# First layer's protein stream: the aggregation of a group's statistics moves behind the statistics of the next group

## The chip, the core and the metric

The kernel runs on one core of a Trainium2 chip. The metric is device time of one execution in microseconds (us). Before the change three runs took 2255.53, 2242.32 and 2259.24 us, median 2255.53. The trace that is read below is of a fourth, profiled execution of 2254.67 us, whose span from the first to the last instruction is 2252.9 us.

The engines are TensorE (PE, with its weight loads as PEld), VectorE (DVE), ScalarE (ACT), GpSimd (POOL) and SyncE (SP, which issues the transfers). They run side by side, each through its own instructions in order, and meet only at semaphores.

## The reference, cut to what matters

The program is two layers over a pair tensor `x` of 256 x 64 tokens with 128 channels. Each layer has a convolution-like pair update and a feed-forward part (a mixture of experts in the first, a recurrence in the second). The change touches the first layer's pair update, and there the branch of `protein_pair`, a tensor of 256 x 256 x 128:

```python
def _ln(x, w):
    m = jnp.mean(x, axis=-1, keepdims=True)
    v = jnp.mean((x - m) ** 2, axis=-1, keepdims=True)
    return (x - m) * jax.lax.rsqrt(v + EPS) * w
...
pp = _ln(protein_pair, ln_w)
...
pp = jax.nn.sigmoid(pp @ gw2) * (pp @ w2 + b2)        # 256 x 256 x 64
...
block1 = jnp.einsum('bikc,bkjc->bijc', pp, ab1)
```

So each of the 65,536 rows of `protein_pair` is normed over its 128 channels, projected to 64 gates and 64 values, gated, and the result multiplied channel by channel with `ab1`. The compound branch (64 x 64 rows) does the same with other weights before it.

## The kernel before, in words

`protein_sums` (L764) handles the rows in four quarters of 128 x 128 rows, each quarter in 32 groups. A group is G = 4 tiles of 128 rows (128 x 4 x 128 elements, 256 KB): 128 groups in all. The work of one group n, by engine, is this.

- SP (`PairStream.load`, L622): one transfer of 256 KB into `stage`, which has four places. The transfer of group n waits until the transposes of group n - 4 are done.
- DVE (`Norm.stats`, L314 to L321): four `bn_stats` (L316) give the statistics of the four tiles into `st`, which has two places; then a wait for those four (`stat`), and four `bn_aggr` (L321) that turn them into mean and variance (`mv`, four places) and signal `agg`.
- POOL (`Norm.rstd`, L335 to L352): waits for `agg`, adds epsilon (L341), negates the mean (L346), raises to the power -1/2 (L349), multiplies the two (L352), and signals `shifted`.
- ACT (`Norm.apply_act`, L375): waits for `shifted` and norms three of the four tiles.
- DVE (`Norm.apply`, L367): norms the fourth tile.
- PE (`Norm.turn`, L388): waits for both, transposes the four tiles into PSUM. Its end is what SP waits for.
- ACT (`Norm.keep_raised`, L403): copies the transposed tiles to SBUF.
- PE (`PairStream.project`, L643): projects them.
- ACT (`PairStream.squash`, L649): the sigmoid of the gates.
- DVE (`PairStream.gate`, L653): multiplies gates and values into the quarter's buffer.

`engine_loop` (L26) sets the order of each engine by lags: in step t an engine does each stage for group t minus its lag, in the order in which the stages are listed. DVE's list is stats (lag 0, with the aggregation in it), apply (1), gate (4), add_blocks (42). ACT's list is apply_act (0), keep (1), squash (2). PE's is turn (0), project (1), block_products (36). POOL's is rstd (0). All four order their work by these lags alone; nothing is planned at run time. PE's block products (L841) of a quarter run in the first 22 steps of a quarter, a quarter and four steps later; there are three per step. DVE's add_blocks (L852) adds their sums in 8 of every 32 steps.

The lags make one dependence across the engines that is not in any single line. In step t ACT does apply_act of group t, keep of t - 1 and squash of t - 2, in this order. So the sigmoid of group t - 2 stands on ACT behind apply_act of group t, which waits for POOL's numbers of group t, which wait for DVE's aggregation of group t. And DVE's gate of group t - 2 waits for that sigmoid.

Of the kernel before, what the change touches and what calls it, by code (L numbers as in the profile page):

```python
# [16 lines left out]
NP_, NC_, E, C = 256, 64, 128, 64  # L17
# [6 lines left out]
EPS_LN = 1e-5  # L24
# [4 lines left out]
def engine_loop(eng, total, unroll, stages, peel=0):  # L29

    lag = max(l for _, l in stages)
    head = min(total, -(-max(lag, peel) // unroll) * unroll)

    for t in range(head):
        for stage, l in stages:
            if t >= l:
                stage(t - l, (t - l) % unroll)
    if total > head:
        with eng.Fori(head // unroll, total // unroll) as i:
            for u in range(unroll):  # L40
                for stage, l in stages:
                    stage(i * unroll + (u - l), (u - l) % unroll)
    for t in range(total, total + lag):
        for stage, l in stages:
            if 0 <= t - l < total:
                stage(t - l, (t - l) % unroll)

class Flow:

    def __init__(self, chip, name, depth=0):  # L50
        self.sem, self.depth = chip.sem(name), depth
# [155 lines left out]
def col(chip, name, k=0, lo=0, hi=P):  # L207
    c = COL[name] + k
    return chip.cols[lo:hi, c:c + 1]
# [63 lines left out]

class Norm:

    def __init__(self, chip, carve, eps, banks, depth=2, zn=None, width=E, by_act=0, by_pool=False, by_root=False):
        self.by_act, self.by_pool, self.by_root = by_act, by_pool, by_root
        if by_root:
            self.root, self.rooted = carve(depth, G), Flow(chip, "norm_rooted")
        if by_pool:  # L280
            self.minus, self.raised = carve(depth, G), Flow(chip, "norm_raised")
        self.chip, self.banks, self.depth = chip, banks, depth
        self.gain = 1.0 if len(eps) == 1 else 1.0 + eps[1]
        self.lift = col(chip, {(EPS_LN,): "eps_ln", (EPS_LNC, EPS_LN): "eps_twice"}[eps])
        self.eps = eps[0] * (eps[1] if len(eps) > 1 else 1.0)
        self.width = width
        self.st = carve(2, G, 6)
        self.mv = carve(depth, G, 2)
        self.r = carve(depth, G)
        self.var, self.shift = carve(depth, G), carve(depth, G)  # L290
        self.shifted, self.applied_act = Flow(chip, "norm_shifted"), Flow(chip, "applied_act", depth)
        self.mhalf = carve(G)
        self.zn = carve(depth, G, width) if zn is None else zn
        self.zt = carve(2, G * P)
        self.stat, self.scaled = Flow(chip, "stat"), Flow(chip, "scaled")
        self.agg = Flow(chip, "agg")
        self.half, self.links, self.paced = chip.sem("half"), chip.sem("links"), chip.sem("paced")
        self.applied = Flow(chip, "applied")
        self.turned = Flow(chip, "turned", depth)
        self.kept = Flow(chip, "kept", len(set(banks)))  # L300
# [11 lines left out]
            self.applied_act.open(act)  # L312

    def stats(self, dve, src, n, u):  # L314
        for t in range(G):
            last = dve.bn_stats(self.st[:, u % 2, t, :], src[:, t, :])  # L316
        self.stat.done(last)
        self.stat.ready(dve, n)
        dve.sem_inc(self.paced, 1)
        for t in range(G):  # L320
            last = dve.bn_aggr(self.mv[:, u, t, :], self.st[:, u % 2, t, :])  # L321
        if self.by_pool or self.by_root:
            self.agg.done(last)
            return
        last.then_inc(self.links, 1)
        dve.wait_ge(self.links, n + 1)
        self.agg.done(dve.scalar_tensor_tensor(self.var[:, u, :], self.mv[:, u, :, 1], self.gain,
                                               self.lift.to_broadcast([P, G]), ALU.mult, ALU.add))
# [273 lines left out]
class PairStream:  # L602

    def __init__(self, chip, carve, carve_lin, gate_w, lin_w, lin_b, g, b=None, scratch=None):
        self.chip = chip
        self.stage = carve(4, G, E)
        self.norm = Norm(chip, carve, (EPS_LN,), banks=(0, 1), depth=4, zn=self.stage, by_act=3, by_pool=True)
        self.lin = Linear(chip, carve_lin, "w", [gate_w, lin_w], [(None, C), (lin_b, C)], g, b, bank=2,
                          scratch=scratch)
        self.sg = carve(2, G, C)  # L610
        self.arrived = [chip.sem(f"arrived{u}") for u in range(4)]
        self.projected = Flow(chip, "projected", 2)
        self.squashed = Flow(chip, "squashed")
        self.gated = Flow(chip, "gated", 2)
# [52 lines left out]
def compound_sums(nc, chip, tag, par, raw_pairs, cp_in=None):  # L667

    carve = Carve(chip.work)
# [3 lines left out]
    with chip.phase(f"{tag}_compound"):  # L673
        if raw_pairs:
            moved = chip.sem("moved")
        else:
            (gate_w, _), (lin_w, lin_b) = par["gates"][0], par["lins"][0]
            stream = PairStream(chip, carve, Carve(chip.small), gate_w, lin_w, lin_b, par["ln_w"])
# [8 lines left out]
        def move(eng, copy, h):  # L687

            j = slice(h * NC_ // 2, (h + 1) * NC_ // 2)
            eng.wait_ge(cp_in, 16 * 2 * 8)  # L690
            copy(cp[:, j, :], raw_compound(chip)[:, j, :]).then_inc(moved, 1)

        with nc.Block() as block:
            @block.sync
            def _(sp):
                if raw_pairs:
                    return
                stream.lin.load(sp)

                def load(n, u):  # L700
                    src = cpv[bass.ds(n * G, G), :, :].rearrange("j k e -> k j e")
                    stream.load(sp, [(0, src), (NC_, src)], n, u)
                engine_loop(sp, groups, 4, [(load, 0)])
# [19 lines left out]
            @block.vector  # L723
            def _(dve):
                if not raw_pairs:
                    stream.gated.open(dve)
                    stream.lin.fold(dve)
                else:
                    move(dve, dve.tensor_copy, 0)
                ab_kept.open(dve)  # L730

                if not raw_pairs:
                    def gate(n, u):
                        stream.gate(dve, cp[:, bass.ds(n * G, G), :], n, u)
                    engine_loop(dve, groups, 4, [(lambda n, u: stream.stats(dve, n, u), 0),
                                                 (lambda n, u: stream.apply(dve, n, u), 1), (gate, 4)])
                for c8 in range(C // 8):
                    for q in range(2):
                        ab_turned.ready(dve, 2 * c8 + q)
                        if c8 >= 2 and q == 0:  # L740
                            summed.ready(dve, (c8 - 2) * 2 + 1)
                        ab_kept.done(dve.tensor_copy(ab2t[:, c8 % 2, 4 * q:4 * q + 4, :].rearrange("p c i -> p (c i)"),
                                                     chip.bank(4 + q)))
# [54 lines left out]
ADD_LAG = 42  # L798

def protein_sums(nc, chip, tag, par, raw_pairs, chunk_in=None):  # L800
# [7 lines left out]
    with chip.phase(f"{tag}_protein"):  # L808
# [6 lines left out]
        else:  # L815
# [3 lines left out]
            stream = PairStream(chip, small, small, gate_w, lin_w, lin_b, par["ln_w"], scratch=scratch)  # L819
# [11 lines left out]
        def dest(n):  # L831
            i = (n % per_chunk) * G
            return by_channel(n // per_chunk)[:, :, i:i + G].rearrange("p c i -> p i c")
# [32 lines left out]
        with nc.Block() as block:  # L866
# [25 lines left out]
            @block.vector  # L892
            def _(dve):
                summed.open(dve)
                if raw_pairs:
                    with dve.Fori(0, ICS) as ic:
                        for kc in range(ICS):
                            for c8 in range(C // 8):
                                accumulate(dve, ic, (ic * 2 + kc) * 8 + c8, c8)
                    return  # L900
                stream.gated.open(dve)
                stream.lin.fold(dve)

                def gate(n, u):
                    blocked.free(dve, n // per_chunk * 8 + 7)
                    stream.gate(dve, dest(n), n, u)

                def add_blocks(n, u):
                    q, r = n // per_chunk, n % per_chunk
                    if r in last_of:  # L910
                        accumulate(dve, q // ICS, q * 8 + last_of.index(r), last_of.index(r))
                engine_loop(dve, quarters * per_chunk, 4,
                            [(lambda n, u: stream.stats(dve, n, u), 0), (lambda n, u: stream.apply(dve, n, u), 1),
                             (gate, 4), (add_blocks, ADD_LAG)],
                            peel=quarters * per_chunk)

            @block.scalar
# [1213 lines left out]
```

## Time and profile before

| | us |
|---|---|
| three runs | 2255.53, 2242.32, 2259.24 |
| profiled execution | 2254.67 |
| its span | 2252.9 |
| DVE busy | 1463.0 (65%) |
| PE busy | 1768.2 (78%) |
| ACT busy | 1255.6 (56%) |
| POOL busy | 1185.7 (53%) |

The page of the profile gives busy shares over the whole program, which is a sequence of stages with different limits. The protein stream of the first layer is one stage of it, from about 204 us to about 501 us, so what a change in it does has to be read from that stretch. The views used are the table of busy time by stretch, the instructions in order of time, and the list of waits.

### The profile page before, as it was taken

How to read it: one execution, taken by the hardware profiler on the slowest of the kernel's cores; microseconds unless marked ns; L12 is line 12 of the kernel's file. 1: busy time of each engine (PE TensorE's matmuls, PEld its weight loads, DVE VectorE, ACT ScalarE, POOL GpSimd, SP SyncE). 2: the span in 40 equal slices, each digit the busy share in tenths (PEclk: the TensorE clock that was granted, in tenths of full speed). 3: DMA queues.
4: the chain of work that ended last, by engine and by line, in shares of the span. 5: the costliest groups of instructions: out<-in, count | busy, mean ns of one | idle time of the engine just before them, and what ended most of it. 6: DMA issues, size and time to landing. Idle time of an engine off the chain costs nothing. (4 is left out here: it accounts for less than half of the span.)

```text
span 2252.9 us, 48349 instructions
## 1 busy us (share of the span) xinstructions
PE 1768.2 (78%) x11055; PEld 1519.2 (67%) x11055; DVE 1463.0 (65%) x6046; ACT 1255.6 (56%) x3198; POOL 1185.7 (53%) x1844
## 2 busy tenths in 40 slices
PE   6967798896655540899999998477866579999995
PEld 5956688884443340799999998345864357878884
DVE  6965899966876651344444443798238977777776
ACT  5765999953443320556656655344446656655554
POOL 5865777740577777355555555788546520002220
PEclk9989999985555555899999999688986879999998
DMA  4021444422222144322222221773752100000004
GB/s 155 0 76 50 126 121 122 122 62 67 67 81 81 53 137 91 83 75 74 75 78 75 76 77 36 228 224 112 147 123 61 51 1 0 0 0 0 0 0 150
DMA packets 247581, 177.99 MB, mean 79 GB/s; under 512 B 93415, under 2 KB 213541, under 8 KB 247468
## 3 DMA queue, kind: packets, MB, share of 16 engines
q1 hardware_dynamic: 230060, 142.71, 23.6%
q0 software_dynamic: 17408, 34.00, 4.6%
q8 instruction: 43, 0.70, 0.1%
q14 instruction: 70, 0.57, 0.1%
HBM read 123.76 MB, written 54.97 MB: 79 GB/s over the span
## 5 line engine op out<-in xcount | busy, mean ns | idle before, releaser
L1597 POOL DMA_INDIRECT choices<-y,small x288 | 286.1, 993 | 220.5 <-ACT y L1627 150.2
L1279 POOL DMA_INDIRECT sorted_tokens<-work x256 | 249.6, 975 | 138.2 <-issue 77.5
L1660 PEld LDWEIGHTS banks<-w,hidden 128*128 128x128 f32 x2304 | 268.1, 192 | 5.5
L1660 PE MATMUL banks<-w,hidden 128*128 128x128 f32 x2304 | 268.5, 275 | 0.0
L1710 PEld LDWEIGHTS banks<-small 128*128 128x128 f32 x1536 | 193.2, 191 | 62.1 <-issue 32.2
L1710 PE MATMUL banks<-small 128*128 128x128 f32 x1536 | 225.3, 283 | 11.8 <-ACT small L1744 8.6
L1791 POOL COPY work_again<-small 128x128 f32 x128 | 38.3, 299 | 349.5 <-DVE small L1774 349.5
L388 PE MATMUL banks<-ident,small 128*128 128x128 f32 x640 | 119.6, 305 | 121.7 <-ACT small L375 77.4
L1701 PE MATMUL banks<-ab_tiles,small 128*128 (+1 forms) x768 | 210.2, 384 | 1.0 <-DVE small L1974 1.0
L1627 ACT ACTIVATE y<-y,small 128x128 f32<-128x128 f32 x288 | 92.3, 391 | 196.3 <-DVE y L1568 196.3
L375 ACT ACTIVATE small<-small 128x128 f32<-128x128 f32 x384 | 161.7, 483 | 32.4 <-POOL small L352 31.2
L388 PEld LDWEIGHTS banks<-ident,small 128*128 128x128 f32 x640 | 77.7, 158 | 149.7 <-issue 67.9
L1621 ACT ACTIVATE hidden<-banks,ab_tiles 128x512 f32<-128x512 f32 x288 | 174.3, 684 | 0.3 <-PE banks L1649 0.2
L1568 DVE TENSOR_TENSOR y<-banks,ab_tiles 128x512 f32<-128x512 f32 x72 | 49.8, 692 | 186.7 <-PE banks L1660 183.8
L349 POOL TENSOR_TENSOR small<-small 128x4 f32<-128x4 f32 x160 | 165.9, 1037 | 0.0
L1746 ACT ACTIVATE small<-small 128x128 f32<-128x128 f32 x256 | 79.2, 309 | 142.8 <-DVE small L1765 142.8
L643 PE MATMUL banks<-small 128*128 128x128 f32 x1024 | 142.6, 283 | 0.0
L1701 PEld LDWEIGHTS banks<-ab_tiles,small 128*128 128x128 f32 x768 | 127.9, 193 | 9.2 <-DVE small L1974 2.2
L388 PE MATMUL banks<-ident,work 128*128 128x128 f32 x320 | 66.6, 346 | 82.0 <-ACT work L375 61.9
L643 PEld LDWEIGHTS banks<-small 128*128 128x128 f32 x1024 | 124.7, 192 | 4.3 <-issue 0.2
L1649 PE MATMUL banks<-z_hi,w_hi 128*128 128x512 f32 x288 | 119.0, 413 | 0.0
L403 ACT ACTIVATE small<-banks 128x512 f32<-128x512 f32 (+1 forms) x192 | 97.3, 507 | 38.0 <-PE banks L388 37.9
(267 smaller groups left out, 4562.7 us busy)
## 6 DMA issues: line engine op xcount, KB each, us to landing
small<-L_conv_protein_pair SPq DMA_DIRECT2D x128, 256.0 KB
rows<-sorted_tokens SPq DMA_DIRECT2D x72, 262.0 KB, 2.8
ab_tiles<-choices SPq DMA_DIRECT2D x32, 512.0 KB, 3.9
work_again<-L_conv_protein_pair SPq DMA_DIRECT2D x32, 512.0 KB, 7.5
x_tiles<-x SPq DMA_DIRECT2D x32, 256.0 KB, 3.7
work<-x SPq DMA_DIRECT2D x32, 256.0 KB, 2.8
after_mixture<-x_tiles SPq DMA_DIRECT2D x32, 256.0 KB, 2.2
work_again<-after_mixture SPq DMA_DIRECT2D x32, 256.0 KB, 2.7
```

The costliest lines, as they stand in the source:

```text
L349: self.scaled.done(pool.tensor_tensor(self.r[:, u, :], self.var[:, u, :], self.mhalf, ALU.pow))
L375: last = act.activation(self.zn[:, u, t, :], src[:, t, :], ACT.Identity, bias=self.shift[:, u, t:t + 1], scale=self.r[:, u, t:t + 1])
L388: last = pe.transpose(self.chip.banks[:, self.banks[u % 2], k * P:(k + 1) * P], src, self.chip.ident[:, :])
L403: self.kept.done(act.activation(out, self.chip.banks[:, self.banks[u % 2], 0:cols], ACT.Identity, bias=1.0))
L643: last = pe.matmul(out[:, t * P:(t + 1) * P], self.norm.zt[:, u % 2, t * P:(t + 1) * P], self.lin.w, start=True, stop=True)
L1279: pool.indirect_dma_start(out=self.sorted, out_offset=bass.IndirectOffsetOnAxis(ap=where[:, u // BATCH, u % BATCH * G + t, k:k + 1], axis= ...
L1597: pool.indirect_dma_start(out=self.out, out_offset=bass.IndirectOffsetOnAxis(ap=where[:, u, t:t + 1], axis=0), in_=y[:, u % 4, t, :], in_o ...
L1621: bent.done(act.activation(hidden[:, u % 2, h, :], chip.bank(h), ACT.Gelu, bias=bias[:, u % 4, h:h + 1]))
L1649: last = pe.matmul(chip.bank(h), w1[a][:, u % 2, h * P:(h + 1) * P], z[b][:, u % 2, :], start=n == 0, stop=n == 2)
L1660: last = pe.matmul(out[:, t * P:(t + 1) * P], hidden[:, u % 2, h, t * P:(t + 1) * P], w2[:, u % 2, h * P:(h + 1) * P], start=h == 0 and t ...
L1701: pe.matmul(cell.sums(par, g), cell.u_w[:, g, :], x, start=g != 1, stop=True, skip_group_check=True)
L1710: last = pe.matmul(cell.sums(par, g)[:, s, :], cell.v_w[:, g, :], cell.h[:, 1 - par, s, :], start=False, stop=True, skip_group_check=True)
```

## The change

Three things are changed in the protein stream, and one in the compound stream.

1. `Norm.stats` ends after the four `bn_stats`; the wait and the four `bn_aggr` are a stage of their own, `gather`.
2. In the protein stream's DVE list gather has lag 1, and apply goes from lag 1 to lag 2. Gate stays at 4, add_blocks at 42. The lists of ACT, PE, POOL and SP are as before.
3. From group 2 on, `bn_stats` of a group also waits for the aggregation of two groups before, since `st` has two places. It is DVE's wait on its own work.
4. The compound stream uses the same class and calls gather with lag 0, right behind stats: its order is as before, with the added wait in two groups.

```diff
     def stats(self, dve, src, n, u):
+        if self.split and isinstance(n, int) and n >= 2:
+            self.agg.ready(dve, n - 2)
+            dve.sem_inc(self.paced, 1)
         for t in range(G):
             last = dve.bn_stats(self.st[:, u % 2, t, :], src[:, t, :])
         self.stat.done(last)
+        if not self.split:
+            self.gather(dve, n, u)
+
+    def gather(self, dve, n, u):
         self.stat.ready(dve, n)
         dve.sem_inc(self.paced, 1)
         for t in range(G):
...
-        self.norm = Norm(chip, carve, (EPS_LN,), banks=(0, 1), depth=4, zn=self.stage, by_act=3, by_pool=True)
+        self.norm = Norm(chip, carve, (EPS_LN,), banks=(0, 1), depth=4, zn=self.stage, by_act=3, by_pool=True,
+                         split=True)
...
                     engine_loop(dve, groups, 4, [(lambda n, u: stream.stats(dve, n, u), 0),
+                                                 (lambda n, u: stream.norm.gather(dve, n, u), 0),
                                                  (lambda n, u: stream.apply(dve, n, u), 1), (gate, 4)])
...
                 engine_loop(dve, quarters * per_chunk, 4,
-                            [(lambda n, u: stream.stats(dve, n, u), 0), (lambda n, u: stream.apply(dve, n, u), 1),
-                             (gate, 4), (add_blocks, ADD_LAG)],
+                            [(lambda n, u: stream.stats(dve, n, u), 0),
+                             (lambda n, u: stream.norm.gather(dve, n, u), 1),
+                             (lambda n, u: stream.apply(dve, n, u), 2), (gate, 4), (add_blocks, ADD_LAG)],
                             peel=quarters * per_chunk)
```

How it moves DVE's instructions shows at the start of the protein stage. `BN_STATS` is the four statistics (one row for the first, which carries the wait, and one for the other three), `BN_AGGR` the aggregation, `TENSOR_SCALAR` the norm of the fourth tile. Before, DVE, from group 0:

```order
L316 BN_STATS small<-small 128x6 [waits l0_protein_arrived0]
L316 BN_STATS small<-small 128x6 x3
L321 BN_AGGR small<-small 128x2 [waits l0_protein_stat]
L321 BN_AGGR small<-small 128x2 x3
L316 BN_STATS small<-small 128x6 [waits l0_protein_arrived1]
L316 BN_STATS small<-small 128x6 x3
L321 BN_AGGR small<-small 128x2 [waits l0_protein_stat]
L321 BN_AGGR small<-small 128x2 x3
L367 TENSOR_SCALAR small<-small 128x128 [waits l0_protein_turned,l0_protein_scaled]
```

The same place now:

```order
L321 BN_STATS small<-small 128x6 [waits l0_protein_arrived0]
L321 BN_STATS small<-small 128x6 x3
L321 BN_STATS small<-small 128x6 [waits l0_protein_arrived1]
L321 BN_STATS small<-small 128x6 x3
L330 BN_AGGR small<-small 128x2 [waits l0_protein_stat]
L330 BN_AGGR small<-small 128x2 x3
L321 BN_STATS small<-small 128x6 [waits l0_protein_arrived2,l0_protein_agg]
L321 BN_STATS small<-small 128x6 x3
L330 BN_AGGR small<-small 128x2 [waits l0_protein_stat]
L330 BN_AGGR small<-small 128x2 x3
L376 TENSOR_SCALAR small<-small 128x128 [waits l0_protein_turned,l0_protein_scaled]
```

The aggregation of group 0 now stands behind the statistics of group 1, that of group 1 behind the statistics of group 2, and the norm of group 0 one step later than before.

Further on, one step of DVE's loop reads the same but for the added wait. The rows of the first step with a gate (`TENSOR_TENSOR`, L653 before, L663 now) and what follows, as they stand now:

```order
L376 TENSOR_SCALAR small<-small 128x128 [waits l0_protein_turned,l0_protein_scaled]
L663 TENSOR_TENSOR work<-small,banks 128x4x64 [waits l0_protein_squashed,l0_protein_blocked]
L321 BN_STATS small<-small 128x6 [waits l0_protein_arrived1,l0_protein_agg]
L321 BN_STATS small<-small 128x6 x3
L330 BN_AGGR small<-small 128x2 [waits l0_protein_stat]
```

The groups behind these rows are others: the gate is of group 0, the statistics that follow are of group 5, and the aggregation is of group 4, where it was of group 5.

On ACT every row stands where it stood. Its first steps in this stage, `L384` norming the three tiles, `L412` the copy, `L659` the sigmoid:

```order
L412 ACTIVATE small<-banks 128x512 [waits l0_protein_turned,l0_protein_projected]
L384 ACTIVATE small<-small 128x128 [waits l0_protein_turned,l0_protein_norm_shifted]
L384 ACTIVATE small<-small 128x128 x2
L412 ACTIVATE small<-banks 128x512 [waits l0_protein_turned,l0_protein_projected]
L659 ACTIVATE small<-banks 128x256 [waits l0_protein_projected]
```

The sigmoid (of group 0) still stands behind the three tiles of group 2, which wait for `norm_shifted` of group 2.

## Rows read from the trace of the kernel before

**Rows 1.** Table by stretch: busy us per engine, PE clock, DMA share, GB/s.

```profile
204.00:483.00 279.00, 234.84 (x1893) 216.77 (x1894) 251.63 (x1300) 250.94 (x633) 207.01 (x512) 0.98 0.42 121
```

**Rows 2.** Instructions in time, 350 to 357 us: start, us, engine, line, operation, [idle before].

```profile
350.32 0.38 DVE L321 BATCH_NORM_AGGREGATE small<-small 128x2 f32<-128x6 f32 x4
...
350.85 0.20 POOL L341 TENSOR_TENSOR small<-small,cols 128x4 f32<-128x4 f32 x1 [0.26 <-DVE small L321]
...
351.27 0.85 DVE L316 BATCH_NORM_STATS2 small<-small 128x6 f32<-128x128 f32 x4
...
352.26 0.38 DVE L321 BATCH_NORM_AGGREGATE small<-small 128x2 f32<-128x6 f32 x4
...
352.34 0.20 POOL L352 TENSOR_TENSOR small<-small 128x4 f32<-128x4 f32 x1
...
352.56 0.32 DVE L367 TENSOR_SCALAR small<-small 128x128 f32<-128x128 f32 x1
352.57 1.26 ACT L375 ACTIVATE small<-small 128x128 f32<-128x128 f32 x3
352.79 0.60 DVE L653 TENSOR_TENSOR work<-small,banks 128x256 f32<-128x256 f32 x1
...
353.23 0.85 DVE L316 BATCH_NORM_STATS2 small<-small 128x6 f32<-128x128 f32 x4
353.74 0.58 ACT L403 ACTIVATE small<-banks 128x512 f32<-128x512 f32 x1
...
354.22 0.36 ACT L649 ACTIVATE small<-banks 128x256 f32<-128x256 f32 x1
...
354.75 0.60 DVE L653 TENSOR_TENSOR work<-small,banks 128x256 f32<-128x256 f32 x1
```

**Rows 3.** Instructions in time, 483 to 500 us, where DVE waits for ACT.

```profile
484.60 0.36 ACT L649 ACTIVATE small<-banks 128x256 f32<-128x256 f32 x1
...
485.06 0.60 DVE L653 TENSOR_TENSOR work<-small,banks 128x256 f32<-128x256 f32 x1 [1.34 <-ACT small L649]
```

**Rows 4.** Waits of the protein stage: us in total, times, longest us.

```profile
DVE small L316 <- DMA small<-L_conv_protein_pair: 3.8, 13, 0.5
```

**Rows 5.** Line L316: count, min/median/max ns of one, first and last start.

```profile
L316 DVE BATCH_NORM_STATS2 small<-small x512: 259/276/296, 204.7 to 480.3; 128x6 f32<-128x128 f32 x171
```

**Rows 6.** DVE in time, 400 to 406 us, a step with add_blocks.

```profile
404.68 0.59 DVE L653 TENSOR_TENSOR work<-small,banks 128x256 f32<-128x256 f32 x1
405.12 0.68 DVE L852 TENSOR_TENSOR ab_tiles<-banks,ab_tiles 128x512 f32<-128x512 f32 x1
405.71 0.48 DVE L316 BATCH_NORM_STATS2 small<-small 128x6 f32<-128x128 f32 x2
```

**Rows 7.** First gate of the stage, and that of group 123.

```profile
215.20 0.60 DVE L653 TENSOR_TENSOR work<-small,banks 128x256 f32<-128x256 f32 x1
...
481.21 0.59 DVE L653 TENSOR_TENSOR work<-small,banks 128x256 f32<-128x256 f32 x1
```

**Rows 8.** DVE in time, 1760 to 1775 us, second layer: statistics behind a met wait.

```profile
1772.76 0.66 DVE L1029 TENSOR_TENSOR x_tiles<-banks,x_tiles 128x512 f32 x1
1773.34 0.86 DVE L316 BATCH_NORM_STATS2 work_again<-x_tiles 128x6 f32 x4
```

**Rows 9.** Transposes of one group, and DVE at the data of its place.

```profile
351.95 0.42 PEld L388 LDWEIGHTS banks<-ident,small 128*128 128x128 f32 x4 [1.23 <-issue]
351.98 0.63 PE L388 MATMUL banks<-ident,small 128*128 128x128 f32 x4 [1.07 <-issue]
...
355.57 0.87 DVE L316 BATCH_NORM_STATS2 small<-small 128x6 f32<-128x128 f32 x4 [0.22 <-DMA small<-L_conv_protein_pair]
```

**Rows 10.** Transposes and projection at the start, 204 to 222 us, at half clock.

```profile
211.00 1.09 PE L388 MATMUL banks<-ident,small 128*128 128x128 f32 x4 [0.42 <-issue]
...
211.88 1.69 PE L643 MATMUL banks<-small 128*128 128x128 f32 x8
```

**Rows 11.** Table by stretch again: second layer's projection; the last block products.

```profile
1440.00:1540.00 100.00, 71.89 (x276) 50.79 (x276) 93.16 (x345) 49.15 (x115) 89.61 (x139) 0.85 0.81 228
490.00:500.00 10.00, 10.00 (x49) 10.00 (x48) 2.07 (x3) 0.00 (x0) 0.00 (x0) 0.50 0.00 0
```

More of the change, by code:

```diff
@@ L274, with __init__ @@
 class Norm:
-    def __init__(self, chip, carve, eps, banks, depth=2, zn=None, width=E, by_act=0, by_pool=False, by_root=False):
+    def __init__(self, chip, carve, eps, banks, depth=2, zn=None, width=E, by_act=0, by_pool=False, by_root=False,
+                 split=False):
         self.by_act, self.by_pool, self.by_root = by_act, by_pool, by_root
+        self.split = split
         if by_root:
```

## The prediction

> **What bounds the kernel now.** The busy shares of the whole program say little here, since the change lies in one stage. I went first to the table by stretch for the protein stage [rows 1]: DVE is busy 251.63 of 279 us and ACT 250.94, PE 234.84, at a clock of 0.98. Two engines at 90% mean that little slack is left between them, so I went on to the instructions in order of time.
>
> One step without add_blocks reads so [rows 2]. DVE starts its statistics at 351.27, the aggregation at 352.26, the norm at 352.56, the gate at 352.79, the next statistics at 353.23: 0.99 + 0.30 + 0.23 + 0.44 = 1.96 us, with no idle time that the profile marks. ACT in the same step starts its three tiles at 352.57, the copy at 353.74, the sigmoid at 354.22. DVE sets the pace, but ACT and POOL are close behind it. The thing to see is a chain from one DVE instruction to another. The aggregation of group t starts at 350.32; POOL begins on it at 350.85 and starts its last operation at 352.34 (ends 352.54); ACT takes it up at 352.57, goes on to the copy at 353.74 and the sigmoid (group t - 2) at 354.22, which ends at 354.58. Where DVE does wait for that sigmoid, it starts 0.10 us behind its end (484.60 + 0.36 = 484.96, gate at 485.06) [rows 3]. So DVE could gate group t - 2 at 354.68 at the earliest; it does so at 354.75. **The chain from an aggregation to the gate that hangs on it takes 4.36 us, and the slack on it is 0.07 us.** DVE does other work in the two steps between.
>
> The list of waits agrees that nothing else holds DVE for long: the data come late 13 times, for 3.8 us in all [rows 4].
>
> **The change part by part.**
>
> *The self-wait goes.* Four statistics take 0.85 us with 0.276 for one [rows 2, 5], so one starts (0.85 - 0.28) / 3 = 0.19 us after the other and a fifth instruction with no wait could start 0.76 to 0.79 us after the first. Now the aggregation starts 0.99 after it, since it waits for its own group's last one. With the next group's statistics in between, the wait is met long before. That frees 0.20 us of DVE's time per step; the lower bound is 0. I take 0.20. (The Trainium skill, VectorE: DVE Perf Modes, "The DRAIN you can't avoid", says that the flush between two VectorE instructions is paid with or without a semaphore, which speaks against this gain; the same page adds that a next instruction that isn't held starts earlier. The starts 0.19 us apart side with the second. By the first, the step below would be 0.10 us longer and the sum 12 us.)
>
> *The added wait and its counter increment.* In the second layer statistics stand behind an already met wait with the same kind of increment, and start 0.58 us after a 128x512 operation [rows 8]; without one they start 0.59 us after another such operation [rows 6]. So I cost them at nothing. The upper bound is that they drain DVE as the self-wait does, behind the gate too: gate to statistics 0.60 + 0.14 in place of 0.44, and 0.99 for the statistics.
>
> *The compound stream.* The order is the same, with two met waits: nothing.
>
> *The aggregation moves one step later.* This decides. ACT's, POOL's and PE's orders stay, so the gate of group t - 2, in DVE's step t + 2, still hangs on the aggregation of group t. That aggregation was in step t, two steps before the gate; it is now in step t + 1, one step before. The chain is the same 4.36 us. Between the start of that aggregation and the gate DVE has only the rest of the aggregation (0.30), a norm (0.23), the gate of the group before (0.44), four statistics (0.79), the next aggregation (0.30) and a norm (0.23): 2.29 us. Then it must stand at the gate. Behind the waiting gate stand the next statistics and the next aggregation, on which POOL, ACT and PE hang in turn, so the whole stage slows down, not DVE alone.
>
> The new step length T follows from the loop that this closes. The aggregation of t is in step t + 1. The gate of t - 2, in step t + 2, starts 4.36 us after it. Behind that gate come the statistics of t + 3 (0.44 later) and the aggregation of t + 2 (0.79 later), in step t + 3, 1.23 us after the gate and with no wait between. So two steps take 2T = 4.36 + 1.23 = 5.59 us, and **T = 2.80 us**, of which DVE works 0.79 + 0.30 + 0.23 + 0.44 = 1.76 and stands 1.04. The upper bound for costly increments is 2T = 4.36 + 0.74 + 0.99, T = 3.05; the lower bound takes 0.05 off the chain for the 0.03 and 0.10 us steps between engines, T = 2.77.
>
> From the gate of group 0 (215.20) to that of group 123 (481.21) are 266.0 us in 123 steps, 2.16 on average [rows 7]: 1.96 and 0.59 to 0.61 more in the steps with add_blocks [rows 6], of which 23 lie between, and a few late transfers. Now 123 x 2.80 = 344.
>
> *add_blocks.* It lies between the gate and the next statistics, on the loop of two steps. Odd and even steps are two interleaved loops, each of which is held up only by its own additions, so of 23 x 0.61 = 14 us about half shows: +7, with bounds 0 and 14.
>
> *Transfers.* The transposes of a group release its place. In the rows they end at 351.98 + 0.63 = 352.61 and DVE finds the data at 355.57, 2.96 us later [rows 9]. Now they would end 3.59 + 0.63 = 4.22 us after the aggregation of their group starts (POOL and ACT as above, 2.25 + 1.26, and 0.08 to PE), and the statistics of four groups on are due 4.36 + 0.44 = 4.80 us after the next group's aggregation, 7.60 after their own. Slack 7.60 - 4.22 - 2.96 = 0.4 us: hidden, but barely.
>
> *PE's clock.* In this stage it was 0.98 at 84% busy. In the second layer's projection, where PE is busy 72% of the time, it was 0.85 [rows 11]. In steps without products PE will be busy for less of a longer step, so I expect stretches at the lower level, 1.2 GHz. There transposes and projection take 1.09 and 1.69 us [rows 10], still off the chain in a step of 2.80. In the 66 steps with products (22 in each of three quarters) six more matmuls at 10 us / 49 = 0.20 [rows 11] make 4.0 us, over 2.80. If a tenth of these steps run so, it costs 66 x 0.1 x 1.2 = 8; I take +6.
>
> *Start and end.* The first aggregation comes one set of statistics later, and the last gates too: +2.
>
> Sum: 344 + 7 + 6 - 266 + 2 = **+93 us**. On the profiled execution's 2254.67 that is 2348 us; its time is 0.9 us under the median of the runs, 2255.53, so I keep 2348.
>
> **The rivals.**
>
> *It does what its order says and nothing waits (faster).* DVE's step falls by 0.20. This needs a chain of at most 2.29 us, or a sigmoid that doesn't stand behind the three tiles; from there on the gate is met. For it: no wait of DVE on ACT shows inside the loop today. Against: the slack of 0.07 is read off directly. It would give up to 123 x 0.20 = 25 us, 2231; ACT's own step (1.17 + 0.48 + 0.30 = 1.95) would cut this to the 24 steps with additions, 5 us, no measurable change. The chance of the two is 0.03: 0.01 and 0.02.
>
> *The transfers become the bound.* If data came 4.0 us after the transposes, the statistics of four groups on would be late by 0.6: three steps carry 4.22 + 4.0 + 0.79, T = 3.00. For it: slack 0.4 only, and 13 late transfers today. Against: the core moves less per us then. 123 x 0.2 = 25 more: 2373. Chance 0.12.
>
> *PE at half clock through the products.* T = 4.0 in 66 steps: 66 x 1.2 = 79 more, 2420. For it: the block products alone run at 0.50 although PE is busy all the time [rows 11]. Against: in this stage they are mixed with projections, and a PE that never pauses on such matmuls should get its clock back. (The Trainium skill, TensorE: Matmul & The Clock Gate, Part 1, says the clock is halved by default and released by sustained activity; by that rule a PE saturated with products would return to full clock, but the 490 to 500 us row shows that busy time alone does not do it.) Chance 0.10.
>
> *A shorter loop than read*, since additions are swallowed and the clock holds: 344 + 2 - 266 = +80, 2335; or only part of the wait shows, to 2300. Chance 0.10. The forecast itself has 0.65.
>
> **How the numbers follow.** The likeliest case spans from 2325 (no additions, full clock, T = 2.77, a run 5 us low) to 2390 (T = 3.05 adds 31, additions in full 7). It takes in the transfers' rival. The range is 2320 to 2395, leaving out PE at half clock and the faster cases. A measurement of this kernel tells about 1% from no change, 23 us. Slower by over 1%: 0.96; within 1%: 0.03; faster: 0.01.
>
> **What would show it.** In the changed kernel's trace the gate should start every 2.8 us or so; DVE should sit idle before nearly each gate, about 1 us each time and 100 to 130 us in all, released by the sigmoid; POOL should wait longer for the aggregation, about 1.1 us a step; the statistics-to-aggregation distance should be 0.79. PE's clock in the stage should fall below 0.98. All other stages should keep their lengths. It is wrong if DVE does not wait at the gate, if the step stays near 2.16, or if the wait is put down to a transfer or PE.

## The result, and the profile after

The changed kernel took 2341.14 us (median of four runs, 2333.71 to 2350.01) against 2251.52 us before (four runs, 2242.32 to 2259.24): a ratio of 1.040, 95% interval 1.036 to 1.044, about 90 us slower. The forecast was 2348, range 2320 to 2395. The profiled execution took 2350.01 us, its span is 2348.2, against 2254.67 and 2252.9 before.

The table by stretch for the stage (columns as in [rows 1]) shows that every engine now works a smaller share of its time, and that PE's clock stays at its full 2.4 GHz:

```profile
240.00:560.00 320.00, 217.48 (x1714) 195.68 (x1714) 217.43 (x1139) 223.28 (x557) 179.96 (x447) 1.00 0.32 92
```

DVE was busy 90% of the stage [rows 1]; it is 68% now (217.43 of 320), ACT 70%. No engine is the bound. The list of waits from 215 to 560 us (who waits for whom, us in total, times, longest) names the ring that they form:

```profile
POOL small L350 <- DVE small L330: 134.0, 111, 3.9
...
DVE work L663 <- ACT small L659: 106.6, 113, 2.1
ACT small L384 <- POOL small L361: 105.0, 111, 2.7
...
DVE small L321 <- DMA small<-L_conv_protein_pair: 7.2, 9, 4.1
```

POOL waits for the aggregation, ACT for POOL, and DVE's gate for ACT's sigmoid, nearly once in each step of the window. That second row has no counterpart in the stage before. Late transfers stay small: 4.1 of the 7.2 us are one wait, at 216.73 us, ahead of the first gate.

In order of time, 240 to 250 us, the rows that answer to [rows 2] (start, us, engine, line, operation, idle before):

```profile
240.15 0.36 DVE L330 BATCH_NORM_AGGREGATE small<-small 128x2 f32<-128x6 f32 x4
...
240.66 0.20 POOL L350 TENSOR_TENSOR small<-small,cols 128x4 f32<-128x4 f32 x1 [1.04 <-DVE small L330]
...
241.77 0.60 DVE L663 TENSOR_TENSOR work<-small,banks 128x256 f32<-128x256 f32 x1 [1.03 <-ACT small L659]
...
242.16 0.20 POOL L361 TENSOR_TENSOR small<-small 128x4 f32<-128x4 f32 x1
242.22 0.84 DVE L321 BATCH_NORM_STATS2 small<-small 128x6 f32<-128x128 f32 x4
242.39 1.26 ACT L384 ACTIVATE small<-small 128x128 f32<-128x128 f32 x3 [0.73 <-POOL small L361]
242.98 0.36 DVE L330 BATCH_NORM_AGGREGATE small<-small 128x2 f32<-128x6 f32 x4
...
243.56 0.57 ACT L412 ACTIVATE small<-banks 128x512 f32<-128x512 f32 x1
...
244.04 0.36 ACT L659 ACTIVATE small<-banks 128x256 f32<-128x256 f32 x1
...
244.51 0.60 DVE L663 TENSOR_TENSOR work<-small,banks 128x256 f32<-128x256 f32 x1 [0.94 <-ACT small L659]
```

Follow the aggregation at 240.15: POOL 240.66 to 242.36, ACT's three tiles at 242.39, copy 243.56, sigmoid 244.04 to 244.40, gate at 244.51. That is 4.36 us from the aggregation of a group to the gate of the group two before it, and so it is, within 0.03, for 115 of the 122 groups from 4 to 125. From the gate at 241.77 to the aggregation at 242.98 it is 1.21. The statistics start at 242.22 and the aggregation 0.76 us later, where it was 0.99 [rows 2]: the self-wait is gone, as meant.

The first gate and that of group 123, which answer to [rows 7]:

```profile
218.03 0.59 DVE L663 TENSOR_TENSOR work<-small,banks 128x256 f32<-128x256 f32 x1
...
573.02 0.60 DVE L663 TENSOR_TENSOR work<-small,banks 128x256 f32<-128x256 f32 x1 [1.04 <-ACT small L659]
```

355.0 us for 123 steps, 2.89 on average, against 266.0 and 2.16. These 89.0 us, 2.8 ahead of the first gate and 1.5 behind the gate of group 123 are 93 of the 95.3 us by which the profiled executions differ. Of the 2.8, 1.9 have arisen before the stage's first statistics (206.61 us, against 204.70), so they are not the stage's own. What lies behind the last gate differs by 2.

### The profile page after: what moved, and what is told of

Its sections match the earlier page's. It is cut to its first block and busy times, and to the rows that moved or that the text cites. A ratio compares the mean times of both kernels' runs of the same rounds, so it can differ in the third digit from the quotient of the medians.

```text
span 2348.2 us, 48477 instructions
## 1 busy us (share of the span) xinstructions
PE 1785.8 (76%) x11055; PEld 1528.4 (65%) x11055; DVE 1458.7 (62%) x6046; ACT 1259.0 (54%) x3198; POOL 1186.7 (51%) x1844
## 5 line engine op out<-in xcount | busy, mean ns | idle before, releaser
L384 ACT ACTIVATE small<-small 128x128 f32<-128x128 f32 x384 | 161.6, 483 | 120.6 <-POOL small L361 120.2
L663 DVE TENSOR_TENSOR work<-small,banks 128x256 f32<-128x256 f32 x128 | 77.1, 602 | 115.5 <-ACT small L659 115.4
L653 PE MATMUL banks<-small 128*128 128x128 f32 x1024 | 143.1, 284 | 0.0
L350 POOL TENSOR_TENSOR small<-small,cols 128x4 f32<-128x4 f32 x160 | 31.8, 199 | 206.6 <-DVE small L330 196.8
L653 PEld LDWEIGHTS banks<-small 128*128 128x128 f32 x1024 | 126.0, 194 | 3.7
```

What stands on the lines that cost most here:

```text
L384: last = act.activation(self.zn[:, u, t, :], src[:, t, :], ACT.Identity, bias=self.shift[:, u, t:t + 1], scale=self.r[:, u, t:t + 1])
L653: last = pe.matmul(out[:, t * P:(t + 1) * P], self.norm.zt[:, u % 2, t * P:(t + 1) * P], self.lin.w, start=True, stop=True)
```

## The experiments

Each expectation stands as it was recorded before its run. "Stage" is the time from the gate of group 0 to that of group 123 in the profiled execution: 266.0 us before, 355.0 with the change. "Quiet steps" are the 29 from gate 5 to gate 34, which have no products or additions: 2.12 us on average before, 2.81 with the change. Ratios are to the kernel before on the same chip.

### The old lags in the new code

```diff
-                             (lambda n, u: stream.norm.gather(dve, n, u), 1),
-                             (lambda n, u: stream.apply(dve, n, u), 2), (gate, 4), (add_blocks, ADD_LAG)],
+                             (lambda n, u: stream.norm.gather(dve, n, u), 0), (lambda n, u: stream.apply(dve, n, u), 1), (gate, 4), (add_blocks, ADD_LAG)],
```

> The changed kernel with the old lags in VectorE's list of the protein stream (aggregation 0, norm 1, gate 4). What is left of the change is the added wait of the statistics on the aggregation of two groups before. Theory (the cost is the distance of one step between the aggregation and the gate that hangs on it): the step is that of before, 2.16 us on average, time 2251 +- 8. Rival (the added waits and counter increments drain VectorE): up to 0.29 us in each of 123 steps, up to 2287.

Measured: 2260.05 us, ratio 1.004 (1.001 to 1.007); stage 270.8. So some 80 of the 90 us come from the lags alone. The steps read as before; gate to statistics is 0.43 (351.24 to 351.67), so the added wait costs nothing where it stands:

```profile
351.24 0.60 DVE L663 TENSOR_TENSOR work<-small,banks 128x256 f32<-128x256 f32 x1
351.67 0.85 DVE L321 BATCH_NORM_STATS2 small<-small 128x6 f32<-128x128 f32 x4
352.67 0.38 DVE L330 BATCH_NORM_AGGREGATE small<-small 128x2 f32<-128x6 f32 x4
```

The rival with drains is out. What the remaining 0.4% is stays open: this profile has 20 late transfers for 7.8 us where [rows 4] has 13 for 3.8, and nothing shows why.

### The gate one step later

```diff
-                             (lambda n, u: stream.apply(dve, n, u), 2), (gate, 4), (add_blocks, ADD_LAG)],
+                             (lambda n, u: stream.apply(dve, n, u), 2), (gate, 5), (add_blocks, ADD_LAG)],
```

> Aggregation lag 1 and norm lag 2 as in the change, but the gate at lag 5. The gate then stands two steps behind the aggregation that it hangs on. Theory of two loops: VectorE no longer waits for the sigmoid; the next loop shows, that of the four places: 4.22 us from an aggregation to the end of its group's transposes, about 3.1 for the transfer, 0.79 from the statistics to the next aggregation, over three steps, T = 2.70, additions hidden in it; 123 x 2.70 = 332 in place of 355, time about 2320, and VectorE's idle time is put down to the transfers. Rival (the gate's wait is the only thing that the change costs): T about 2.0 to 2.16, time 2235 to 2255. Rival (the gate's wait is not the cause): 2341.

Measured: 2331.60 us, ratio 1.039 (1.035 to 1.044); stage 344.7, quiet steps 2.76. DVE's waits, 215 to 560 us, are one row:

```profile
DVE small L321 <- DMA small<-L_conv_protein_pair: 100.1, 114, 2.2
```

Not one wait for the sigmoid is left, and yet only 10 of the 89 us in the stage come back: nearly all of the wait went over to the transfers. The loop of four places has three links on three steps: from an aggregation to the end of its group's transposes, the transfer, and the statistics up to the next aggregation. In the quiet steps they take 4.27, 3.23 and 0.79 us on average, and 8.29 / 3 = 2.76 is the measured step. The expectation had 4.22 and 3.1 for the first two, and let the additions vanish; it was 12 us low by both. The rival that the gate's wait is the only cost (2235 to 2255) falls. The rival that it is not the cause (2341) can't be told from 2331.60 by the ratios, 1.039 against 1.040; it is half right, since a second loop stood just behind the first. What shows the gate's loop at work are the two runs on the length of its chain, below.

### Only the norm one step later

```diff
-                             (lambda n, u: stream.norm.gather(dve, n, u), 1),
+                             (lambda n, u: stream.norm.gather(dve, n, u), 0),
```

> Aggregation at lag 0 as before, only VectorE's norm of the fourth tile at lag 2, gate 4. The chain from aggregation to gate has two steps again. Theory of two loops: the transposes of a group now wait for a norm that comes two steps behind its statistics, so a place comes free at 2.28 us into step n + 2 and is needed again at the start of step n + 4: 2T = 2.28 + 3.1, T = 2.69, time about 2318, idle time put down to the transfers. Rival (only the aggregation's move costs): 2251.

Measured: 2329.72 us, ratio 1.038 (1.035 to 1.042); stage 349.7. DVE's waits, 215 to 560 us:

```profile
DVE small L321 <- DMA small<-L_conv_protein_pair: 68.3, 89, 3.1
DVE work L663 <- ACT small L659: 4.0, 6, 1.5
```

The aggregation is where it was, the gate hardly waits, and the kernel is nearly as slow. So the change tightened two loops at once, and the transfers' loop alone costs nearly as much as both. The rival that only the aggregation's move costs is out. That the gate's loop alone would cost as much was not run (it needs five places with lags 1, 2, 4). What speaks for it is the change itself, where DVE waits for the sigmoid nearly once a step and the data are seldom late. The median time from transposes to data is 3.24 us here, so the loop gives (2.28 + 3.24) / 2 = 2.76, for 2.84 measured in the stage; the rest stays open.

### The sigmoid ahead of the copy

```diff
                             [(lambda n, u: stream.apply_act(act, n, u), 0),
-                             (lambda n, u: stream.keep(act, n, u), 1),
-                             (lambda n, u: stream.squash(act, n, u), 2)])
+                             (lambda n, u: stream.squash(act, n, u), 2),
+                             (lambda n, u: stream.keep(act, n, u), 1)])
```

> The changed kernel, with ScalarE's sigmoid of group t - 2 ahead of its copy of group t - 1. That takes the copy (0.48 us) out of the chain from aggregation to gate: 3.88. Theory: 2T = 3.88 + 1.23 gives 2.56 for this loop, the transfers' loop has 2.70 and is the bound then; time about 2320, waits of VectorE on both. Rival (the gate's wait on ScalarE is only where the delay shows, and its cause is a transfer or TensorE): no change, 2341.

Measured: 2336.93 us, ratio 1.040 (1.037 to 1.044), which cannot be told from the change itself; stage 343.7, 11 us shorter in the profiled executions. From 299 to 306 us, an aggregation, the sigmoid that stands behind its three tiles, and the gate:

```profile
300.07 0.36 DVE L330 BATCH_NORM_AGGREGATE small<-small 128x2 f32<-128x6 f32 x4
...
302.28 0.87 DVE L321 BATCH_NORM_STATS2 small<-small 128x6 f32<-128x128 f32 x4 [0.64 <-DMA small<-L_conv_protein_pair]
302.31 1.26 ACT L384 ACTIVATE small<-small 128x128 f32<-128x128 f32 x3 [0.89 <-POOL small L361]
...
303.48 0.36 ACT L659 ACTIVATE small<-banks 128x256 f32<-128x256 f32 x1
...
303.95 0.59 DVE L663 TENSOR_TENSOR work<-small,banks 128x256 f32<-128x256 f32 x1 [0.29 <-ACT small L659]
```

303.95 - 300.07 = 3.88, and so it is, within 0.03, in 115 of 122 groups: the 0.48 us left the chain to the hundredth. This, and not the time, speaks against the rival, which had 2341 too. The step did not follow to 2.56 (quiet steps 2.78), since the transfers' loop took over, as the late data at 302.28 show. From 215 to 560 us DVE waits 62.1 us for the sigmoid and 29.6 for transfers. The expected 2320 was too low, as in the run with the gate moved.

### A longer chain

Two more negations on POOL per group, between the aggregation and ACT:

```diff
             pool.tensor_scalar(self.minus[:, u, :], self.mv[:, u, :, 0], -1.0, None, ALU.mult)
+            if self.split:
+                pool.tensor_scalar(self.shift[:, u, :], self.mv[:, u, :, 0], -1.0, None, ALU.mult)
+                pool.tensor_scalar(self.unused, self.mv[:, u, :, 0], -1.0, None, ALU.mult)
```

> The changed kernel with two more negations of the mean on GpSimd (0.23 us each, their results unused) between the aggregation and ScalarE, in the compound stream too. The chain from aggregation to gate grows by 0.46 to 4.82. Theory: two steps share it, 2T = 4.82 + 1.23, T = 3.02, 0.23 a step more than 2.80, +28 us in the stage and about 3 in the compound stream: 2341 + 31 = 2372. The transfers' loop would reach only (8.3 + 0.46) / 3 = 2.92. Rival (GpSimd's time is hidden, since it waits 1.1 us a step for the aggregation): 2341.

Measured: 2356.35 us, ratio 1.047 (1.043 to 1.051), 15 above the change; stage 374.0, 19 above. In order of time, 250 to 256 us, POOL from the first operation on:

```profile
252.08 0.20 POOL L352 TENSOR_TENSOR small<-small,cols 128x4 f32<-128x4 f32 x1 [0.87 <-DVE small L332]
252.24 0.23 POOL L357 TENSOR_SCALAR small<-small 128x4 f32<-128x4 f32 x1
...
252.43 0.22 POOL L359 TENSOR_SCALAR small<-small 128x4 f32<-128x4 f32 x1
...
252.62 0.22 POOL L360 TENSOR_SCALAR small<-small 128x4 f32<-128x4 f32 x1
252.80 1.04 POOL L363 TENSOR_TENSOR small<-small 128x4 f32<-128x4 f32 x1
```

Two operations cost less than their 0.23 us each: from the first operation to the power it is 0.72 against 0.39 with the change (240.66 to 241.05), and the chain grew from 4.36 to 4.70. Half of that is 0.17 a step, 123 x 0.17 = 21 us, and the stage grew by 19; (4.70 + 1.23) / 2 = 2.97 against 2.95 in quiet steps. POOL waits 0.87 us for DVE here, so it has time to spare, and yet what is added to it is paid, by half. The rival of hidden time is out. DVE's waits from 219 to 594 us show that the gate's loop is the bound here by itself:

```profile
DVE work L668 <- ACT small L664: 133.5, 120, 2.1
DVE small L323 <- DMA small<-L_conv_protein_pair: 1.3, 4, 0.6
```

The expectation was 16 us too high. Some 9 of them are in the stage (28 expected, 19 measured), since the two operations lengthened the chain by 0.34 us and not by 0.46; the rest is not explained.

### Five places

The stage's memory is full, so a fifth place needs room. In three runs ACT writes the sigmoid into the quarter's buffer in place of a buffer of its own, and the gate works there:

```diff
-        self.stage = carve(4, G, E)
+        self.places, self.stage = places, carve(places, G, E)
...
-        self.sg = carve(2, G, C)
+        self.sg = carve(2, G, C) if places == 4 else None
...
+                def squash(n, u):
+                    blocked.free(act, n // per_chunk * 8 + 7)
+                    act.sem_inc(paced_act, 1)
+                    stream.squash(act, n, u, dest(n))
```

Two more things differ, which the cut does not show: the loops of SP, POOL and ACT are written out step by step, as DVE's is, and POOL's sum of variance and epsilon shares its room with the result of the power.

The lists of VectorE's stages differ (aggregation, norm, gate): 1, 2, 5 in the first, 0, 1, 4 in the second; 0, 1, 5 with the norm listed ahead of the aggregation in the third.

> Lags 1, 2 and 5 (aggregation, norm, gate), and five places for the data instead of four. To make room ScalarE writes its sigmoid into the quarter's buffer, with a stride, and VectorE gates there. Both loops are then loosened. Theory: transfers (4.22 + 3.26 + 0.79) / 4 = 2.07, ScalarE 1.95, TensorE 2.0 in steps with products: 123 x 2.07 = 255 against 266 before, time about 2240. If a third loop holds it near 2.8: about 2330. If the strided writes slow ScalarE, it is the bound and shows as such.

> The lags of before (0, 1, 4) with five places, sigmoid into the buffer as in the run beside it. Theory: before, four places held the quiet steps at 2.1 us, where VectorE's work is 1.96; with five they take 1.96, the steps with additions 2.57 as before: 1.96 + 23 x 0.61 / 123 = 2.07, 255 us against 266, time about 2240. Rival (the transfers were no bound before): 2251.

> Five places, and the norm of the group before between the statistics and the aggregation of the same step (lags 0, 1, 0, gate 5), so that the self-wait is covered without moving the aggregation to another step. VectorE's step is 1.76, with additions 1.87 on average; ScalarE 1.95, TensorE 2.0 with products. Theory: 1.97 on average, 242 us against 266, time about 2227, faster than both kernels. Rival (VectorE's 0.20 us buys nothing, since ScalarE and TensorE are as tight): as with five places and the old lags, 2240.

Measured: 2249.82 us (ratio 0.9995, 0.997 to 1.002), 2270.12 (1.008, 1.005 to 1.011) and 2275.93 (1.010, 1.007 to 1.013); stages 263.6, 280.2 and 282.1. The first is the answer to the question of cause: **with both loops loosened, by the fifth place and by the gate at lag 5, the changed order costs nothing: 355.0 us went back to 263.6.** DVE's waits from 215 to 470 us in it:

```profile
DVE small L324 <- DMA small<-L_conv_protein_pair: 4.4, 6, 1.7
DVE work L667 <- ACT work L663: 4.2, 20, 0.4
```

All three came in above their expectation (2240, 2240, 2227). The first has quiet steps of 2.07 us, the number expected, but by luck: the sum was that of the transfers' loop, and data come late in only 2 of these 29 steps. ACT is the engine near its bound there, busy 60.03 of the 61 us from 226 to 287:

```profile
226.00:287.00 61.00, 47.26 (x356) 41.17 (x357) 58.74 (x298) 60.03 (x148) 47.42 (x119) 1.00 0.46 130
```

What loads ACT and DVE is the sigmoid in the quarter's buffer, written and read with a stride. In the second run, from 249 to 255 us:

```profile
251.08 0.59 ACT L663 ACTIVATE work<-banks 128x256 f32<-128x256 f32 x1
...
251.47 0.38 DVE L333 BATCH_NORM_AGGREGATE small<-small 128x2 f32<-128x6 f32 x4
...
251.99 0.70 DVE L667 TENSOR_TENSOR work<-work,banks 128x256 f32<-128x256 f32 x1
...
252.60 0.87 DVE L324 BATCH_NORM_STATS2 small<-small 128x6 f32<-128x128 f32 x4
```

The sigmoid takes 0.59 us in place of 0.36, and gate to statistics is 0.61 in place of 0.44. DVE's step is 2.15 then, the same as the quiet steps', and in this layout the changed order with its gate at lag 5 is 16.6 us shorter in the stage than the old one: what the self-wait gives back does show once DVE is the bound. In the third the norm comes too early for POOL, which DVE waits for 92 times, 22.4 us, from 215 to 470 us.

### Five places, the sigmoid untouched

The room comes from one transposed copy instead of two:

```diff
-        self.zt = carve(2, G * P)
+        self.zts = 1 if depth == 5 else 2
+        self.zt = carve(self.zts, G * P)
...
-        self.projected = Flow(chip, "projected", 2)
+        self.projected = Flow(chip, "projected", 2 if places == 4 else 1)
```

> Lags 1, 2, 5 with five places; the room for the fifth comes from holding one group's transposed copy instead of two, so the sigmoid keeps its own buffer and its 0.36 us. VectorE's step is 1.76 (1.87 with additions spread over it), ScalarE's 1.95, TensorE's 2.0 with products, the transfers' loop 2.07. New and unmeasured: the copy of group t - 1 now waits for the projection of t - 2; from copy to copy that is 0.57 + 0.15 + 1.13 + 0.10 = 1.95, just as tight. Theory (both loops loosened, VectorE's saving shows): 2.0 to 2.08 a step, 246 to 256 us against 266, time 2230 to 2241 against 2250. Rival (the single copy becomes the bound): above 2.16 a step, no faster than before.

> The same layout with the lags of before (0, 1, 4) in VectorE's list. Beside its twin it shows what the moved aggregation is worth once places and gate don't bind. Theory: quiet steps 1.96 in place of 2.12, steps with additions 2.57, 2.07 on average, 255 us against 266, time about 2240, slower than the twin by 0 to 9 us. Rival (five places buy nothing, since additions pay for all late transfers): 2250.

Measured: 2247.71 us (ratio 0.998, 0.996 to 1.001) with lags 1, 2, 5, and 2243.31 (0.995, 0.992 to 0.998) with the old lags; the stage is 256.4 in both, 9.6 shorter than before. The second is the one kernel of this study that beats both, by half a per cent. Its quiet steps take 1.964 us, as worked out, and it has no late transfer in the stage. So before the change, too, the four places held the quiet steps: 2.12 with DVE's own step at 1.96.

One rival to the fifth place was not run: the written-out loops alone. They let SP issue a transfer sooner behind the end of the transposes. Before the change they end at 242.01, and the issue is at 242.24:

```profile
241.38 0.63 PE L388 MATMUL banks<-ident,small 128*128 128x128 f32 x4 [0.36 <-issue]
242.24 0.40 SPq L622 DMA_DIRECT2D small<-L_conv_protein_pair  x1
```

In the second of these runs they end at 241.85, and the issue is at 241.88:

```profile
241.22 0.63 PE L401 MATMUL banks<-ident,small 128*128 128x128 f32 x4 [0.36 <-issue]
241.88 0.39 SPq L637 DMA_DIRECT2D small<-L_conv_protein_pair  x1
```

An estimate of its share: before the change a group needs 5.26 us from its statistics to the end of its transposes and 3.15 more (medians) to the statistics that take its place, together 8.41 us on four steps, 2.10 a step. With 0.22 less it would be 2.05. So at most some 0.05 of the 0.15 us can come from the loops, and the rest needs the place.

In the first the transfers are late 27 times, 12.5 us, from 215 to 470 us:

```profile
DVE small L325 <- DMA small<-L_conv_protein_pair: 12.5, 27, 1.1
DVE work L668 <- ACT small L664: 3.1, 11, 0.3
```

There the fifth place is spent on the longer way from statistics to transposes, and the changed order gains nothing over the old one in this layout.

## Why the prediction was right

The sum was 344 + 7 + 6 - 266 + 2 = +93, 2348 on the profiled execution, which took 2350.01; its span grew by 95.3. The term that carries it, 344 for the steps, holds. That the rest comes within 2 us is luck: the clock's term was 6 too high, the additions about 4 too low, start and end 2 too low (1.9 us had arisen ahead of the stage), and 2 us lie behind it.

- **The chain.** 4.36 us from aggregation to gate, read before, stands within 0.03 in 115 of 122 groups after, with the shorter chain at 3.88 and the longer at 4.70. This number carried the forecast. It could be read because its links hardly ever queued: over the stage before, from an aggregation to 0.10 us behind the end of the sigmoid on its chain, the median is 4.37 us.
- **The slack** of 0.07 us was that of one step, and not typical. It is under 0.1 in 17 of 122 groups, and its median is 0.51. Another step of the kernel before, with 0.43 (the sigmoid ends at 244.00, the gate starts at 244.53):

```profile
239.74 0.38 DVE L321 BATCH_NORM_AGGREGATE small<-small 128x2 f32<-128x6 f32 x4
...
243.64 0.36 ACT L649 ACTIVATE small<-banks 128x256 f32<-128x256 f32 x1
...
244.53 0.58 DVE L653 TENSOR_TENSOR work<-small,banks 128x256 f32<-128x256 f32 x1
```

The forecast did not hang on it, since a slack of 0.5 is as small against the 2.07 us that the chain lacked (4.36 against 2.29).
- **The step.** (4.36 + 1.23) / 2 = 2.80; quiet steps 2.81 (gate to aggregation is 1.21, which by the same sum gives 2.79). That a chain over two steps is paid by half in each was borne out by the longer chain (19 us for 0.34 us, against 42 if it were paid in full).
- **The self-wait.** 0.20 expected, 0.99 to 0.76 measured. (The Trainium skill's sentence that the flush is paid with or without a semaphore, in VectorE: DVE Perf Modes, "The DRAIN you can't avoid", does not describe this pair: the distance did fall. The Trainium skill's other sentence there, that a next instruction that is not held starts earlier, fits the 0.76.) By the sum, the gain lay inside the ring: without it the loop would be 0.1 us a step longer; no run with these lags shows that.
- **The added wait** cost nothing: gate to statistics is 0.43 with it, 0.43 or 0.44 before.
- **Additions** were put at 7 us with bounds of 0 and 14. 355.0 less 123 x 2.80 leaves 10.6, a few late transfers included.
- **PE's clock** was put at +6, and no such cost shows: the granted clock was 1.00 from 240 to 560 us, although PE was busy only 68% of it, and 55% of the quiet stretch from 240 to 300, both less than the 72% of the stretch with 0.85 [rows 11]. This term failed. Busy share did not order the stretches; the direction "busy for less, so it slows" was taken from one row. Only at the start was the clock at its lower level for longer, until 222 us where it had been 213. The first five steps took 15.3 us, 1.3 more than five of 2.80; late data fall there too, and the two are not separated.

```profile
206.00:222.00 16.00, 7.57 (x32) 6.67 (x33) 8.15 (x50) 7.28 (x18) 8.01 (x20) 0.50 0.33 97
240.00:300.00 60.00, 33.22 (x252) 28.99 (x252) 39.45 (x217) 42.99 (x108) 34.13 (x85) 1.00 0.33 95
```

- **Transfers**: "hidden, but barely" was true but understated. As the run with the gate moved shows, their loop is at 2.76, 0.04 under the gate's. Had the forecast asked what is late next, it would have said that moving the gate gives nearly nothing back.
- **What held the kernel before** was misread. The 266.0 us were put down to steps of 1.96, the additions and a few late transfers, but 123 x 1.96 + 14 + 4 is 259. The missing 7 lie in steps stretched by the four places: quiet steps took 2.12, not 1.96, and 1.964 with a fifth place. The sum did not need this, since it took the 266.0 as measured.
- **The rivals.** DVE stood at the gate 113 times from 215 to 560 us, so "nothing waits" was wrong; the transfers were not the bound in the change, but were once the gate was moved; PE at half clock through the products did not occur. Of the shorter loop (2335) one half came true, since the clock held, but the additions were not swallowed.

## What to carry to other kernels

When a step of a hand-lagged pipeline is moved one stage later on one engine, list every instruction that hangs on it through the other engines' order, up to where it comes back to the same engine, and compare that chain with the steps that are left between the two; a loss over k steps is paid at 1/k in each. Do the same for the buffers: how long a place is held, plus its refill, over the number of steps. Read the slack on such a chain over the whole stage, not in one step. Here freeing a tenth of the time of an engine that was 90% busy gave nothing as long as a loop through the other engines or the buffers set the step; it showed only where that engine was itself the bound.

## What the runs showed of the hardware

- A 128x256 sigmoid from PSUM took 0.59 us when it was written with a stride into the quarter's buffer, against 0.36 into a packed buffer of its own. DVE's gate on it took 0.61 us up to the next instruction against 0.44 (five places, old lags). Whether the stride or the other buffer makes the difference was not separated.
- GpSimd's small negations (128x4) started 0.19 us apart, though each is shown as 0.22 to 0.23 us long (the longer chain).
- With the issuing engine's loop written out, a transfer was issued 0.03 us behind the end of the transposes that free its place, and with the loop as it was before 0.23 to 0.27 us behind it (every run with five places against every run with four).
- In the changed kernel the granted clock of TensorE stayed at 1.00 for over 300 us of a rhythm with an idle time of 0.4 to 1.7 us ahead of the transposes in every step.
